# Scores and turned scores of alternating row halves, another order of heads, weights split on GpSimd

## The edit

A list HEADS gives the head that is computed at each place: 0, 2, 1, 3, then the same within each following four. The turned scores at place n and the scores 16 pairs (two places of heads) further on then always lie in opposite row halves, where they lay in the same half before. Their four matmuls, issued before as turned, turned, scores, scores, are issued as turned, scores, turned, scores, behind both waits. The two weight splits leave VectorE, which now only copies the turned coupling weights out of PSUM; GpSimd makes the eight steps of the splits, in front of its other preparation. The first exponential waits for the first split (it shares the buffer), and the GRU's matmuls for both.

```diff
--- before.py
+++ after.py
@@ -35,6 +35,8 @@
 MASK_ROW = DH - 1
 MAX_ROW = DH * (DH - PARTS) + DH - 1
 HP = H // 2
+
+HEADS = [4 * (g // 4) + (0, 2, 1, 3)[g % 4] for g in range(H)]
 
 NHEAD = B * H
 GROUP = 4
@@ -111,7 +113,8 @@
         whh_rest = pt[:, 0:3, :].rearrange("p k n -> p (k n)").rearrange("p (k n) -> p k n", k=HALF)
         whh_parts = sb("whh_parts", [P, PARTS, HALF, GATES * D], BF16)
         cpl = sb("cpl", [P, HALF, D])
-        cpl_rest = norm
+        cpl_rest = norm[:]
+        cpl_whole = sb("cpl_whole", [P, HALF, D])
         cpl_parts = sb("cpl_parts", [P, PARTS, HALF, D], BF16)
         rows = sb("rows", [30, P])
         cols = sb("cols", [P, 30])
@@ -207,6 +210,7 @@
         y_copied, y_turned, recip_ready, ynorm_ready, x1_ready, xs_ready = (
             sem("y_copied"), sem("y_turned"), sem("recip_ready"), sem("ynorm_ready"), sem("x1_ready"), sem("xs_ready"))
 
+        weight_parts = sem("weight_parts")
         cols_tr, cpl_tr, prep_step, prep_ready = sem("cols_tr"), sem("cpl_tr"), sem("prep_step"), sem("prep_ready")
         gi_mm, gi_ready = sem("gi_mm"), sem("gi_ready")
 
@@ -393,6 +397,19 @@
                                     pattern=[[-1, P]], channel_multiplier=1).then_inc(ident_ready, 1)
             nc.gpsimd.memset(vs[:], 1.0).then_inc(vs_filled, 1)
             nc.gpsimd.memset(ones[:], 1.0).then_inc(rows3_ready, 1)
+            pool.wait_ge(rec_loaded, 6 * 16)
+            weight_step = 0
+            for src, rst, parts in ((whh[:], whh_rest, whh_parts), (cpl_whole[:], cpl_rest, cpl_parts)):
+                if weight_step:
+                    pool.wait_ge(prep_ready, 1)
+                nc.gpsimd.tensor_copy(parts[:, 0, :, :], src).then_inc(weight_parts, 1)
+                pool.wait_ge(weight_parts, weight_step + 1)
+                nc.gpsimd.tensor_tensor(rst, src, parts[:, 0, :, :], ALU.subtract).then_inc(weight_parts, 1)
+                pool.wait_ge(weight_parts, weight_step + 2)
+                nc.gpsimd.tensor_copy(parts[:, 1, :, :], rst).then_inc(weight_parts, 1)
+                pool.wait_ge(weight_parts, weight_step + 3)
+                nc.gpsimd.tensor_tensor(parts[:, 2, :, :], rst, parts[:, 1, :, :], ALU.subtract).then_inc(weight_parts, 1)
+                weight_step += 4
             pool.wait_ge(mask_loaded, 16)
             pool.wait_ge(w3_loaded, 64)
             pool.wait_ge(proj_ready, 8)
@@ -421,7 +438,7 @@
 
             def add_y(r):
 
-                h, at = r // PER_HEAD, GROUP * (r % PER_HEAD)
+                h, at = HEADS[r // PER_HEAD], GROUP * (r % PER_HEAD)
                 pool.wait_ge(ynorm_ready, r + 1)
                 x_g = xs[:, DH * h:DH * h + DH, :, at:at + GROUP].rearrange("p d o g -> p o g d")
                 nc.gpsimd.tensor_tensor(x_g, x_g, ynorm[:, r % 2, :, :, :], ALU.add).then_inc(x1_ready, 1)
@@ -542,11 +559,13 @@
 
             def max_stack(h):
                 act.wait_ge(nmx_stored, 16 * (h + 1))
-                at = 64 * (h % 2) + MAX_ROW
-                act.dma_start(qs[at:at + 2 * DH + 1:DH, h // 2, :, :].rearrange("p b t -> p (b t)"), nmx_dram[h]).then_inc(nmx_stacked[h % 2], 16)
+                at = 64 * (HEADS[h] % 2) + MAX_ROW
+                act.dma_start(qs[at:at + 2 * DH + 1:DH, HEADS[h] // 2, :, :].rearrange("p b t -> p (b t)"), nmx_dram[h]).then_inc(nmx_stacked[h % 2], 16)
 
             def exponentials(n):
                 act.wait_ge(st_ready, n + 1)
+                if n == 0:
+                    act.wait_ge(weight_parts, 4)
                 if n >= PT_SLOTS and n % GROUP == 0:
                     act.wait_ge(pv_ready, (n - PT_SLOTS) // GROUP + 1)
                 nc.scalar.activation(pt_of[n // GROUP % 2][:, n % GROUP, :], st_bank[n % 2], ACT.Exp).then_inc(pt_ready, 1)
@@ -825,14 +844,7 @@
             for tile in (hst[:, 0, :, :], q_raw[:], qe[0][:]):
                 step(nc.vector.tensor_copy(tile, start))
             step(nc.vector.tensor_scalar(pv[0][:], start, -P_SHIFT, None, ALU.add))
-            for src, rst, parts in ((cpl_ps, cpl_rest, cpl_parts), (whh[:], whh_rest, whh_parts)):
-                n = step(nc.vector.tensor_copy(parts[:, 0, :, :], src))
-                dve.wait_ge(prep_step, n)
-                n = step(nc.vector.tensor_tensor(rst[:], src, parts[:, 0, :, :], ALU.subtract))
-                dve.wait_ge(prep_step, n)
-                n = step(nc.vector.tensor_copy(parts[:, 1, :, :], rst[:]))
-                dve.wait_ge(prep_step, n)
-                n = step(nc.vector.tensor_tensor(parts[:, 2, :, :], rst[:], parts[:, 1, :, :], ALU.subtract))
+            n = step(nc.vector.tensor_copy(cpl_whole[:], cpl_ps))
             dve.wait_ge(prep_step, n)
             nc.vector.memset(recip[:], 0.0).then_inc(prep_ready, 1)
             dve.wait_ge(xs_ready, B // 2)
@@ -1003,13 +1015,13 @@
 
 
             def place(m):
-                h, b = divmod(m, B)
-                return b, 64 * (h % 2), h // 2
-
-            def scores(m):
+                g, b = divmod(m, B)
+                return b, 64 * (HEADS[g] % 2), HEADS[g] // 2
+
+            def scores_wait(m):
 
                 b, at, hp = place(m)
-                if m % (2 * B) == 0:
+                if b == 0:
                     pe.wait_ge(qk_stacked[hp], 12 * 16)
                 if m == 0:
                     pe.wait_ge(mask_stacked, 2 * 16)
@@ -1017,12 +1029,15 @@
                     pe.wait_ge(rest_ready, 8)
                 if m >= 3:
                     pe.wait_ge(mx_ready, m - 2)
-                for t in range(2):
-                    mm = nc.tensor.matmul(s_bank[m % 3][:, D * t:D * t + D], qs[at:at + ROWS, hp, b, P * t:P * t + P],
-                                          ks[at:at + ROWS, hp, b, :], start=True, stop=True)
-                mm.then_inc(s_ready, 1)
-
-            def scores_t(n):
+
+            def scores_half(m, t):
+                b, at, hp = place(m)
+                mm = nc.tensor.matmul(s_bank[m % 3][:, D * t:D * t + D], qs[at:at + ROWS, hp, b, P * t:P * t + P],
+                                      ks[at:at + ROWS, hp, b, :], start=True, stop=True)
+                if t == 1:
+                    mm.then_inc(s_ready, 1)
+
+            def scores_t_wait(n):
 
                 b, at, hp = place(n)
                 if b == 0:
@@ -1032,14 +1047,17 @@
                     pe.wait_ge(vs_ready, 4)
                 if n >= 2:
                     pe.wait_ge(pt_ready, n - 1)
-                for t in range(2):
-                    mm = nc.tensor.matmul(st_bank[n % 2][:, D * t:D * t + D], ks[at:at + ROWS, hp, b, P * t:P * t + P],
-                                          qs[at:at + ROWS, hp, b, :], start=True, stop=True)
-                mm.then_inc(st_ready, 1)
+
+            def scores_t_half(n, t):
+                b, at, hp = place(n)
+                mm = nc.tensor.matmul(st_bank[n % 2][:, D * t:D * t + D], ks[at:at + ROWS, hp, b, P * t:P * t + P],
+                                      qs[at:at + ROWS, hp, b, :], start=True, stop=True)
+                if t == 1:
+                    mm.then_inc(st_ready, 1)
 
             def weighted(r):
 
-                h, at = r // PER_HEAD, GROUP * (r % PER_HEAD)
+                h, at = HEADS[r // PER_HEAD], GROUP * (r % PER_HEAD)
                 pe.wait_ge(pt_ready, GROUP * (r + 1))
                 if r == 0:
                     pe.wait_ge(y_cleared, 1)
@@ -1077,7 +1095,9 @@
 
             max_turns, y_turns = [0], [0]
             for m in range(LEAD):
-                scores(m)
+                scores_wait(m)
+                for t in range(2):
+                    scores_half(m, t)
                 if m == B + 3:
                     turn_max(0)
             for n in range(NHEAD + GROUP + TURN):
@@ -1088,9 +1108,14 @@
                 if 0 <= r < NGROUP and step == 0:
                     turn_y(r)
                 if n < NHEAD:
-                    scores_t(n)
+                    scores_t_wait(n)
                 if n + LEAD < NHEAD:
-                    scores(n + LEAD)
+                    scores_wait(n + LEAD)
+                for t in range(2):
+                    if n < NHEAD:
+                        scores_t_half(n, t)
+                    if n + LEAD < NHEAD:
+                        scores_half(n + LEAD, t)
                 r, step = divmod(n - PV_BEHIND, GROUP)
                 if 0 <= r < NGROUP and step == 0:
                     weighted(r)
@@ -1108,6 +1133,7 @@
                 mm.then_inc(gi_mm, 1)
 
 
+            pe.wait_ge(weight_parts, 8)
             pe_gru(pe, 0, 0, JT)
             pe_gru(pe, 1, 0, GRU_CUT)
             for i in range(T):
```

## The program it belongs to

```python
def _L0_cond_ref(x, mask, Wq, Wk, Wv, b):        # x (8, 128, 256), 16 heads of 8
    Q, K, V = (proj(Wq), proj(Wk), proj(Wv))
    att = jnp.einsum('bhqd,bhkd->bhqk', Q, K) * (1.0 / math.sqrt(Dh)) + b[0]
    att = att * m + (1.0 - m) * NEG_INF
    att = jax.nn.softmax(att, axis=-1)
    y = jnp.einsum('bhqk,bhkd->bhqd', att, V)
...
x = x + _L0_cond_ref(x, cond_2048, L0_cond_Wq, L0_cond_Wk, L0_cond_Wv, L0_cond_b)
x = x + _L1_cond_ref(cond_2048, x, L1_cond_W_ih, L1_cond_W_hh, L1_cond_b_ih, L1_cond_b_hh)
x = x + _L2_cond_ref(cond_2048, cond_2048, x, L2_cond_coupling, L2_cond_bias)
x = x + _L3_cond_ref(x, cond_2048, L3_cond_Wq, L3_cond_Wk, L3_cond_Wv, L3_cond_Wo)
```

## The kernel as it stood

| what | us |
|---|---|
| time, median of 3 runs (1007.72 to 1021.42) | 1007.82 |
| the profiled execution | 1006.15 |
| its span | 1004.4 |
| TensorE busy | 789.6 |
| VectorE busy | 804.0 |
| ScalarE busy | 432.8 |
| GpSimd busy | 453.9 |

### Profiler output for the unedited kernel

One profiled execution on the slowest core, in us unless ns is written; L12 is line 12 of the kernel. 1 busy time (PEld: TensorE's weight loads), 2 busy tenths in 40 slices (PEclk: granted clock), 3 DMA queues, 4 the chain that ended last, 5 costly groups with the idle time before them and its releaser, 6 DMA issues.

```text
span 1004.4 us, 48644 instructions
## 1 busy us (share of the span) xinstructions
PE 789.6 (79%) x18376; PEld 628.2 (63%) x18376; DVE 804.0 (80%) x5686; ACT 432.8 (43%) x2049; POOL 453.9 (45%) x2205
## 2 busy tenths in 40 slices
PE   4588999977777777777777777777777777777797
PEld 2344444434777767767777777777777677677574
DVE  5765465511999999999999999999999999999466
ACT  3245454444444444444444444444444444444331
POOL 2211121112565665665565555555655656655100
PEclk9668586698555555555555555555555555555699
DMA  8233000000000000000000000000000000000000
GB/s 221 90 104 111 5 4 4 3 3 1 3 5 4 4 4 4 3 5 4 4 4 5 3 5 4 4 4 5 4 5 4 4 4 5 4 4 4 3 11 31
DMA packets 9954, 17.57 MB, mean 17 GB/s; under 512 B 3450, under 2 KB 6328, under 8 KB 9592
## 3 DMA queue, kind: packets, MB, share of 16 engines
q1 hardware_dynamic: 8456, 13.03, 4.6%
q10 hardware_dynamic: 1264, 1.44, 0.4%
HBM read 4.62 MB, written 1.26 MB: 6 GB/s over the span
## 4 chain that ended last, share of the span: by engine, by line
DVE 59%; PE 22%; ACT 10%; issue 6%; DMA 2%; POOL 1%; SPq 0%; ACTq 0%; POOLq 0%; DVEq 0%
DVE tst L647 7%; DVE tst L651 6%; ACT tst L483 5%; DVE cub L656 5%; DVE base L664 5%; PE psum L1050 4%; DVE u L642 4%; PE psum L1036 4%; DVE p L667 4%; DVE gsum L636 4%; ACT rz L465 3%; PE psum L1021 3%; DVE q L670 3%; PE psum L1106 2%; PE psum L946 2%
## 5 line engine op out<-in xcount | busy, mean ns | idle before, releaser
L946 PE MATMUL psum<-tst,cpl_parts 128*128 128x8 bf16 x12288 | 412.2, 169 | 155.6 <-ACT tst L483 155.3
L946 PEld LDWEIGHTS psum<-tst,cpl_parts 128*128 128x128 bf16 x12288 | 370.9, 105 | 188.8 <-ACT tst L483 187.9
L930 PE MATMUL psum<-hst,whh_parts 128*128 128x24 bf16 (+2 forms) x4608 | 158.8, 174 | 7.1 <-DVE hst L632 2.7
L930 PEld LDWEIGHTS psum<-hst,whh_parts 128*128 128x128 bf16 x4608 | 143.3, 104 | 15.0 <-ACT psum L461 3.2
L847 DVE TENSOR_REDUCE mx<-psum 128x2 f32<-128x512 f32 x128 | 86.5, 688 | 65.9 <-PE psum L1021 65.5
L483 ACT ACTIVATE tst<-q 128x16 f32<-128x16 f32 x256 | 55.3, 216 | 178.1 <-DVE q L670 178.1
L647 DVE TENSOR_TENSOR tst<-tst 128x16 f32<-128x16 f32 x512 | 94.1, 184 | 28.9 <-ACT tst L483 19.8
L651 DVE TENSOR_TENSOR tst<-tst 128x16 f32<-128x16 f32 x512 | 98.5, 192 | 0.1
L664 DVE SCALAR_TENSOR_TENSOR base<-cub,lin 128x16 f32<-128x16 f32 x512 | 86.0, 168 | 0.2
L486 ACT ACTIVATE sq<-q 128x16 f32<-128x16 f32 x384 | 78.6, 205 | 0.0
L465 ACT ACTIVATE rz<-gsum 128x32 f32<-128x32 f32 x128 | 29.4, 229 | 103.9 <-DVE gsum L636 103.9
(11 more groups left out here) (174 smaller groups left out, 1550.0 us busy)
## 6 DMA issues: line engine op xcount, KB each, us to landing
qs<-q_parts SPq DMA_DIRECT2D x48, 64.0 KB, 2.0
ks<-k_parts SPq DMA_DIRECT2D x48, 64.0 KB, 2.0
mask<-in_cond ACTq DMA_DIRECT2D x1, 1024.0 KB, 5.2
xn<-in_x SPq DMA_DIRECT2D x1, 1024.0 KB, 7.3
qs<-fill SPq DMA_DIRECT2D x2, 512.0 KB, 7.5
ks<-fill SPq DMA_DIRECT2D x2, 512.0 KB, 10.7
result<-qs SPq DMA_DIRECT2D x8, 128.0 KB, 1.7
whh<-in_L_cond_W_hh SPq DMA_DIRECT2D x1, 768.0 KB
```

The source lines that it names most:

```text
L930: mm = nc.tensor.matmul(gh_ps[:, j, 0:g, :], whh_parts[:, w, k, P * j:P * j + P], h_up[:, 0:g, k, :], start=(w == 0 and k == 0), stop=(w = ...
L946: mm = nc.tensor.matmul(couple_ps[:, o, :], cpl_parts[:, w, k, P * o:P * o + P], t_up[:, g, k, :], start=(g == 0 and w == 0 and k == 0), s ...
```

## A guess before measuring

The prediction took TensorE to bound the attention at half clock; 13.5 x 1.4 + 14.5 x 0.25 = 22.5 us saved, plus at most 1 us from the splits, gave 985 us, range 967 to 1003.

## Measured

The kernel now needs 3.4% less time.

The changed kernel takes 977.75 us (median of 4 runs, 972.8 to 982.94) against 1009.87 us before (4 runs): a ratio of 0.966, 95% interval 0.957 to 0.975. Ratios here leave disturbed executions out, while medians count all of them. The profiled execution took 976.91 us, its span is 975.0 us.

The account below looks back on a forecast made before the run.

Parts of the forecast that it names:

- TensorE limits the attention where its clock is at 0.50: In the attention, about 40 to 220 us: TensorE is the limit at half clock, 19.85 of 20 us busy.
- The two halves would run at once: Attention score matmuls in opposite row halves overlap, so a group's scores cost 1.72 us instead of 3.44 at half clock.
- A group of four pairs at half clock would go from 6.1 to 4.7 us: Attention group at half clock: overlapped scores, less some 0.3 us for drains and waits, take 6.09 us to about 4.7.
- A group at full clock would save 0.25 us: Attention group at full clock, about 4.0 us: saves 0.25 us, as ScalarE, VectorE and semaphores bound much of it.
- The mix of clocks would stay: From 60 to 200 us: about 82 us at half clock, 13.5 groups saving 1.4 us each; 58 at full, 14.5 groups.
- a shift of the clock: TensorE's clock in the attention may shift: all half leaves about 16 us of the gain, more full clock adds.
- At most 1 us from the splits leaving VectorE: Ahead of the first maxima: VectorE's weight splits leave the chain; second DMA stack and busier GpSimd limit it to 1 us.
- The counter case: Attention: halves run in series, turned scores arrive one matmul later, GpSimd's splits delay first maxima about 5 us; 1014 us.

## Looking back

### Why the prediction was right in its time, and where one of its steps failed

**The main cause is the clock, and behind it the number of array rows at work.** The kernel before, its scores multiplied over all 128 rows and nothing overlapped, took 978.7 us, the changed kernel 977.75 us. The same multiplications over 64 rows took 1017.38 us, the kernel before, which also multiplies them over 64, took 1009.87 us. With 128 rows at work, whether in one matmul or in two side by side, TensorE's granted clock stayed at 1.00 nearly throughout the attention; with 64 it lay at 0.50 for long stretches. In the profiled executions, from the first weighted product (by V, behind every fourth pair) to the last, the kernel before took 157.5 us (59.90 to 217.40), the one with all rows and no overlap 125.6 us (60.57 to 186.16), and the changed kernel 123.7 us (59.55 to 183.24). So 31.9 of 33.8 us are there without any overlap. That two matmuls over 64 rows each hold the clock as one over 128 does is inferred from this; that they have to lie in opposite halves is shown, as the heads in their old order took 1009.61 us.

The prediction was 985 us, within 967 to 1003, and 977.75 us was measured. The time lies in the range, but most of it was gained in another way than the one that was summed up, so the hit is in part luck. Step by step:

- *TensorE limits the attention where its clock is at 0.50.* Right: there it was busy for 19.85 us of 20, and a group of four pairs took 6.09 to 6.62 us.
- *The two halves would run at once.* Right: in the changed kernel a turned and a plain score start at the same moment, and with the heads back in their old order they start 0.11 us apart and the time was 1009.61 us. The Trainium skill, TensorEngine Tiling (Array Packing), section Key Properties, says that different tiles can run their weight loads and matmuls in parallel; this trace agrees, with both starts at 107.08 us.
- *A group of four pairs at half clock would go from 6.1 to 4.7 us.* Right in direction, too large in size: with the splits back on VectorE the first group had the overlap and a clock of 0.50 throughout, and took 5.10 us against 6.09 for the same group of the kernel before, so 1.0 us was saved and not 1.4. The groups without overlap also alternate between 6.09 and 6.62 us, so there were about 13 of them in 82 us and not 13.5.
- *A group at full clock would save 0.25 us.* Right in size: two groups went from 7.95 to 7.50 us, so 0.22 us each.
- *The mix of clocks would stay, with 82 us at half clock, so that 13.5 groups save 1.4 us each.* This is the step that failed. It carried 19 of the 22.5 us forecast, and it priced groups that hardly exist afterwards: from 62 to 165 us the changed kernel had the clock at 0.50 for some 4 us only. Groups that had taken 6.09 to 6.62 us took about 3.75 us, not 4.7. The prediction named a shift of the clock as something that would add to the gain, but left it out of the sum; hence 985 us forecast and 977.75 measured.
- *At most 1 us from the splits leaving VectorE, as the second head needs a second stack of DMAs and GpSimd is busy longer.* It came to nothing: with the splits back on VectorE the kernel took 975.19 us. With the heads in their old order the move did bring the first turned scores forward, from 55.19 to 54.16 us. With the new order they started at 55.84 us, because TensorE waited until 49.35 us for the second head's stack. That stack was late for a reason that the prediction did not have: beside GpSimd's splits three of VectorE's subtractions for the queries and keys took 2.37, 1.13 and 2.77 us instead of 0.68.
- *The counter case, halves in series and the first maxima held back by about 5 us, with 1014 us.* Its condition did not occur with the new order of heads. With the old order and the rest of the change the halves ran in series and the time was 1009.61 us, but nothing was held back: the first turned scores started 1.0 us earlier than before.

The Trainium skill, TensorE: Matmul & The Clock Gate, Part 1, says that the throttled state is the default and activity releases it. Taken as busy time, this trace disagrees: from 100 to 120 us the kernel before was busy for 19.85 of 20 us at 0.50, while the changed kernel was busy for 14.43 of 20 us at 1.00. Between the two runs of equal count and columns the rows at work made the difference (978.7 us with 128, 1017.38 with 64).

What stays open: why a kernel with 64 rows at work sometimes keeps the full clock for long. With the heads in their old order the profiled execution, the fastest of ten, held it from about 86 to 185 us, and the same multiplications over 64 rows held it for nearly all of the time from 143 to 205 us. Executions of the kernel before on one chip went from 989.38 us at a mean granted clock of 0.607 to 1034.11 us at 0.566, the slower ones by and large at the lower clock. The changed kernel was at 0.50 from 168 to 192 us, where only turned scores are left; with the splits on VectorE the attention ended at 1.00. Whether idle rows that hold zeros would count as rows at work was not tried.

### What to carry to other kernels

Before pricing a saving on TensorE, read the granted clock of the stretch and ask whether the change alters how much of the array is in use: here that was worth some 32 us, and the overlap itself a few. Matmuls of 64 rows that follow one another closely belong in opposite row halves, and the placement of the operands decides this: with the new placement and the old issue order the kernel took 979.48 us, as good as 977.75. Before a preparation is moved to another engine, look at what runs beside it there: GpSimd's splits held up work of VectorE that the DMAs waited for, and the move brought nothing (977.75 us with it, 975.19 without).

### What the runs showed of the hardware that was not expected

TensorE started a matmul in one row half ahead of an earlier one in the other half: with two turned scores issued before two plain ones, the first plain score started at 102.43 us, 0.01 us behind the first turned one and 0.11 us before the second turned one at 102.54. The Trainium skill, TensorE: Matmul & The Clock Gate, Part 3, section The mechanism, says that matmuls are strictly in order in start and end; for the starts this trace differs, and the measurement decides.

The granted clock stayed at 0.50 under an engine that was busy without a break, 19.85 us of 20, when only 64 rows were at work (the kernel before, 100 to 120 us), and was at 1.00 from 140 to 160 us under the same loop; no run shows what raised it.

VectorE's subtractions that write bf16 parts of the queries and keys, 0.68 us long as a rule, took 2.37, 1.13 and 2.77 us while GpSimd made the weight splits, and each ended about 0.55 us behind an instruction of GpSimd (20.88 behind 20.33, 22.74 behind 22.19, 26.25 behind 25.71 us). The same three times were measured with the heads in their old order.
